# Flamingo block with a selective scan: the causal convolution moved from VectorE into the input projection on TensorE

**Profile.** How to read it: one execution, slowest core, us unless ns; L and a number is a source line. 1 busy time by engine, 2 the same in 40 slices (tenths; PEclk the granted TensorE clock), 3 DMA queues, 4 the chain that set the end, 5 groups by cost and what they waited for, 6 DMA issues and landing times. The chain is left out here.

```text
span 247.0 us, 2768 instructions
## 1 busy us (share of the span) xinstructions
PE 196.9 (80%) x864; PEld 97.5 (39%) x864; DVE 181.6 (74%) x287; ACT 131.9 (53%) x288; POOL 124.6 (50%) x109
## 2 busy tenths in 40 slices
PE   2657980598358799939998579999949999988994
PEld 1223840152001244514454234555513555555662
DVE  0699669979999997995677997565989938631514
ACT  2568692589244588542566842465677342352332
POOL 0105533469439477827685977459499730102000
PEclk9995996578555569995999755999976799999999
DMA  7700467113310304000005031000000000000000
GB/s 208 244 0 19 120 155 304 44 45 84 86 42 0 85 3 127 0 3 3 0 1 149 0 98 53 0 0 0 21 3 23 1 0 3 21 0 21 0 24 21
DMA packets 17214, 12.42 MB, mean 50 GB/s; under 512 B 1736, under 2 KB 16560, under 8 KB 17072
## 3 DMA queue, kind: packets, MB, share of 16 engines
q1 hardware_dynamic: 15872, 11.14, 15.1%
q10 hardware_dynamic: 1328, 1.10, 1.5%
HBM read 8.03 MB, written 4.19 MB: 49 GB/s over the span
## 5 line engine op out<-in xcount | busy, mean ns | idle before, releaser
L493 POOL TENSOR_TENSOR state<-state,c_rep 128x1024 f32<-128x1024 f32 x31 | 74.8, 2414 | 49.0 <-DVE state L751 48.8
L751 DVE TENSOR_TENSOR_SCAN state<-da,du_ps 128x512 f32<-128x512 f32 x64 | 77.3, 1208 | 0.0
L980 PE MATMUL work<-ew,xnt 128*128 128x256 f32 x256 | 77.0, 426 | 0.0
L535 ACT ACTIVATE da<-delta_ps,a_neg 128x256 f32<-128x256 f32 x128 | 53.1, 471 | 29.8 <-PE delta_ps L899 27.0
L636 ACT ACTIVATE relus<-work,mask 128x256 f32<-128x256 f32 x64 | 30.1, 474 | 58.5 <-PE work L980 51.3
L742 DVE TENSOR_TENSOR du_ps<-du_ps,b_rep 128x512 f32<-128x512 f32 x64 | 43.8, 684 | 22.3 <-PE du_ps L899 17.7
L899 PE MATMUL du_ps<-stack,spread 96*128 96x512 bf16 x60 | 28.9, 482 | 30.9 <-DVE state L751 27.2
L980 PEld LDWEIGHTS work<-ew,xnt 128*128 128x128 f32 x256 | 45.8, 199 | 12.2 <-issue 1.1
L899 PE MATMUL delta_ps<-stack,spread 96*128 96x512 bf16 x60 | 28.9, 482 | 0.0
L899 PEld LDWEIGHTS du_ps<-stack,spread 96*128 96x128 bf16 x60 | 6.6, 110 | 50.1 <-DVE state L751 42.8
L939 PE MATMUL y_ps<-state,gather 128*32 128x256 f32 x256 | 25.5, 480 | 0.3 <-DVE state L863 0.3
(11 more groups left out here) (89 smaller groups left out, 206.2 us busy)
## 6 DMA issues: line engine op xcount, KB each, us to landing
turn<-parts SPq DMA_DIRECT2D x9, 256.0 KB, 2.6
stack<-turn SPq DMA_DIRECT2D x18, 128.0 KB, 2.9
ew<-ew_in SPq DMA_DIRECT2D x1, 2048.0 KB, 9.2
xs<-x_in ACTq DMA_DIRECT2D x1, 1024.0 KB, 9.9
out<-x SPq DMA_DIRECT2D x8, 128.0 KB, 1.7
turn<-parts SPq DMA_DIRECT2D x6, 128.0 KB, 1.9
stack<-turn SPq DMA_DIRECT2D x12, 64.0 KB, 2.0
ctx<-ctxt SPq DMA_DIRECT2D x2, 256.0 KB, 4.7
```

The source lines that it names most:

```text
L493: nc.gpsimd.tensor_tensor(strips, strips, c_wide, ALU.mult).then_inc(scaled, 1)
L535: ins = nc.scalar.activation(da[:, m % DA_RING, cols], delta_ps[:, m % 2, cols], ACT.Exp, scale=a_neg[:, at:at + 1])
L751: nc.vector.tensor_tensor_scan(state[:, m // NU % RING, cols], da[:, m % DA_RING, :], du_ps[:, m % DU_RING, :], 0.0, ALU.mult, ALU.add).th ...
L980: ins = nc.tensor.matmul(ps, xnt[:, b, t, k, :], ew[:, k, cols], start=False, stop=(k == 1))
```

**Starting point.**

- time, median of 3 runs: 249.41 us (246.58 to 251.55)
- the profiled execution's own time, and its span: 248.83 us, 247.0 us
- mean granted TensorE clock in it: 0.827
- busy: PE, DVE: 196.9 us (80%), 181.6 us (74%)
- busy: ACT, POOL: 131.9 us (53%), 124.6 us (50%)

**Task.**

```
# ctx_1024 (4, 256, 128), x (4, 256, 256); DI = 256 channels, DC = 4 taps, 16 states a channel; per element:
x   = einsum('ed,bld->bel', in_proj_w, ctx)             # 128 -> 256
xc  = causal depthwise conv of x over l, DC taps (conv_w)
u   = silu(xc + conv_b)
x_dbl = einsum('ke,bel->bkl', x_proj_w, u)              # -> dt_lo (8), Bm (16), Cm (16)
delta = softplus(dt_proj_w @ dt_lo + dt_proj_b);  A = -exp(A_log)
state_t = state_(t-1) * exp(delta_t A) + delta_t u_t B_t;   y_t = state_t . C_t
y   = (y + D * u) * silu(layernorm(x))
x1  = x + tanh(g_xattn) * y^T
out = x1 + tanh(g_ffn) * mean of the 2 chosen of 8 experts relu(layernorm(x1) @ expert_w + expert_b)
```

**Change tried.** The weights of the input projection are multiplied by each tap on DVE (taps loaded as rows broadcast to all partitions), and the convolution becomes four matmuls, each on columns shifted by one position more, that add up in PSUM. Before the first bank this is done for element 0 alone; elements 1 to 3 have theirs in banks 0 to 13 of element 0's scan, where silu is made of two exponentials and a logarithm on ACT and a multiplication on DVE. D*u is added by PE, as a matmul with a diagonal matrix, into y_ps, so that the gate has one DVE operation instead of three. Three steps instead of two are spread directly, the states are summed two steps behind instead of three, the experts of an element are spread over 13 banks from the 10th instead of 10 banks from the 12th, the matmul of the expert bias takes 128 rows (zeros but for three) instead of 3, and PE starts with 34 matmuls of ones.

```diff
-DIRECT = 2
-SUM_LAG = 3
+DIRECT = 3
+SUM_LAG = 2
+WARM = 34
...
-FIRST = (("dt_lo", 0), ("b_rep", 0), ("dt0", 0), ("dt1", 0), ("c_rep", 0), ("dt_lo", 1), ("b_rep", 1))
-
-
-PREPARE = (("dt_lo", -26), ("b_rep", -25), ("c_rep", -24), ("dt0", -22), ("dt1", -22), ("soft", -20), ("delta", -19),
-           ("high", -18), ("rest", -17), ("mid", -12), ("low", -9))
-PREPARE_1 = (("c_rep", 0), ("dt0", 0), ("dt1", 0), ("soft", 0), ("delta", 3), ("high", 4), ("rest", 5), ("mid", 7),
-             ("low", 8))
+FIRST = (("dt_lo", 0), ("dt0", 0), ("dt1", 0), ("b_rep", 0))
+
+
+PREPARE = (("dt_lo", -20), ("b_rep", -19), ("c_rep", -18), ("dt0", -18), ("dt1", -18), ("soft", -16), ("delta", -15),
+           ("high", -14), ("rest", -13), ("mid", -10), ("low", -8))
+PREPARE_1 = (("dt_lo", 3), ("b_rep", 3), ("c_rep", 4), ("dt0", 4), ("dt1", 4), ("soft", 5), ("delta", 6), ("high", 7),
+             ("rest", 7), ("mid", 9), ("low", 9))
+
+INPUT = {1: ((0, 0), 1, 2), 2: ((6, 7), 8, 9), 3: ((10, 11), 12, 13)}
 
 Z_AT = (("z_exp", 6), ("z", 13))
 
-FINISH = (("gate", 4), ("yt", 5), ("residual", 5), ("normalize", 7), ("xt", 8), ("logits", 11), ("choose", 11))
-UNITS_FROM = 12
-UNITS_IN = 10
+FINISH = (("gate", 3), ("yt", 4), ("residual", 4), ("normalize", 6), ("xt", 7), ("logits", 9), ("choose", 9))
+UNITS_FROM = 10
+UNITS_IN = 13
 FINISH_LAG = 4
 
-AHEAD = (("yt", 5), ("residual", 1), ("normalize", 3), ("xt", 0), ("logits", 2), ("choose", 1))
+AHEAD = (("yt", 3), ("residual", 1), ("normalize", 2), ("xt", 0), ("logits", 1), ("choose", 1))
...
+    at[0].append(("c_rep", 0))
+    for b, (halves, sigmoid, activate) in INPUT.items():
+        for h, bank in enumerate(halves):
+            at[bank].append(("in", b, h))
+        at[sigmoid].append(("sigmoid", b))
+        at[activate].append(("u", b))
...
-        eb_rows = sb("eb_rows", [PARTS, NE * DI], BF16)
-        ones = sb("ones", [PARTS, P], BF16)
-        conv = sb("conv", [P, H, NB * L])
+        eb_rows = sb("eb_rows", [P, NE * DI], BF16)
+        ones = sb("ones", [P, P], BF16)
+        minus_cb = sb("minus_cb", [P, H])
+        sig = sb("sig", [P, H, L])
...
-        yd = ctx[:, 0:H * L].rearrange("p (h l) -> p h l", h=H)
-        yz = ctx[:, H * L:2 * H * L].rearrange("p (h l) -> p h l", h=H)
+        yz = sb("yz", [P, H, L])
+        skip = sb("skip", [P, H, P])
...
+        def await_u(eng, b):
+
+            if b:
+                for h in range(H):
+                    await_read(eng, "in", b, h)
+            else:
+                eng.wait_ge(u_first, H)
...
-            for q in range(NB // PAIR):
-                cols = slice(q * PAIR * L, (q + 1) * PAIR * L)
-                sp.dma_start(ctx[:, cols], ctxt[:, cols]).then_inc(ld_ctx[q], 16)
+            for tap in reversed(range(DC)):
+                sp.dma_start(taps[:, tap, :], taps_in[tap:tap + 1, :].broadcast_to([P, DI])).then_inc(ld_taps[tap], 16)
+                if tap == DC - 1:
+                    sp.dma_start(ctx[:, 0:L], ctxt[:, 0:L]).then_inc(ld_ctx[0], 16)
             sp.dma_start(w_xp[:], xpt).then_inc(ld_xp, 16)
             sp.dma_start(w_dt[:], dtwt).then_inc(ld_xp, 16)
+            sp.dma_start(direct[:], direct_in).then_inc(ld_direct, 16)
+            sp.dma_start(ctx[:, L:], ctxt[:, L:]).then_inc(ld_ctx[1], 16)
             sp.dma_start(spread[:], pick_in).then_inc(ld_sel, 16)
             sp.dma_start(gather[:], gather_in).then_inc(ld_sel, 16)
-            sp.dma_start(direct[:], direct_in).then_inc(ld_direct, 16)
             sp.dma_start(ident[:], ident_in).then_inc(ld_sel, 16)
...
+            nc.gpsimd.memset(eb_rows[:], 0.0).then_inc(eb_cleared, 1)
...
-            act.dma_start(xs[:], x_in.rearrange("b (h p) l -> p (b h) l", p=P)).then_inc(ld_x, 16)
+            for q in range(2):
+                pair = slice(q * PAIR, (q + 1) * PAIR)
+                act.dma_start(xs[:, pair], x_in[pair].rearrange("b (h p) l -> p (b h) l", p=P)).then_inc(ld_x[q], 16)
...
-            def activate_u(b):
-                act.wait_ge(conv_done, H * (b // PAIR + 1))
-                nc.scalar.activation(u[:, b], conv[:, :, b * L:(b + 1) * L], ACT.Silu).then_inc(u_done, 1)
+            def first_u():
+                for h in range(H):
+                    act.wait_ge(in_ready, h + 1)
+                    nc.scalar.activation(u[:, 0, h, :], du_ps[:, h, 0:L], ACT.Silu, bias=v("conv_b", h)).then_inc(
+                        u_first, 1)
+
+            def exp_in(b, h):
+                ps = await_slot(act, "in", b, h)
+                if h == 0 and b == 1:
+                    act.wait_ge(cb_made, 1)
+                if h == 0 and b > 1:
+                    await_u(act, b - 1)
+                nc.scalar.activation(sig[:, h, :], ps, ACT.Exp, bias=minus_cb[:, h:h + 1], scale=-1.0).then_inc(
+                    sig_exped, 1)
+
+            def sigmoid(b):
+                act.wait_ge(sig_exped, H * b)
+                nc.scalar.activation(sig[:], sig[:], ACT.Ln, bias=1.0).then_inc(sig_lned, 1)
+                act.wait_ge(sig_lned, b)
+                nc.scalar.activation(sig[:], sig[:], ACT.Exp, scale=-1.0).then_inc(sig_done, 1)
...
-            activate_u(0)
-            activate_u(1)
-            run["dt_lo"](0)
-            run["b_rep"](0)
-            activate_u(2)
-            activate_u(3)
+            first_u()
             nc.scalar.preload_act_table_set("natural_log_exp_and_others")
             nc.scalar.activation(a_exp[:], v("a_log"), ACT.Exp).then_inc(a_exped, 1)
             for n, hs in enumerate(halves_of(0)):
                 run[f"dt{n}"](0)
                 soften_exp(0, n, hs)
-            for name in ("c_rep",):
-                run[name](0)
+            run["b_rep"](0)
             act.wait_ge(a_made, 1)
+            exp_delta(0)
             high(0, 0)
-            run["dt_lo"](1)
+            exp_delta(1)
             mid(0, 0)
             high(0, 1)
-            exp_delta(0)
-            run["b_rep"](1)
             mid(0, 1)
-            for m in range(1, ACT_AHEAD):
-                exp_delta(m)
+            act.wait_ge(ld_sel, 48)
+            for h in range(H):
+                nc.scalar.activation(skip[:, h, :], ident[:], ACT.Copy, scale=v("d", h)).then_inc(skip_made, 1)
...
-            def convolve(q):
-
-                cols = slice(q * PAIR * L, (q + 1) * PAIR * L)
-                step_of = [0] * H
-                for lag in range(1, DC):
-                    for h in range(H):
-                        ps = in_bank(q, h).rearrange("p (b l) -> p b l", b=PAIR)
-                        acc = conv[:, h, cols].rearrange("p (b l) -> p b l", b=PAIR)
-                        if lag == 1:
-                            dve.wait_ge(tap_done, H * q + h + 1)
-                        else:
-
-                            dve.wait_ge(dve_step, step_of[h])
-                        ins = nc.vector.scalar_tensor_tensor(
-                            out=acc[:, :, lag:], in0=ps[:, :, :L - lag], scalar=v("conv_w", h * DC + DC - 1 - lag),
-                            in1=acc[:, :, lag:], op0=ALU.mult, op1=ALU.add)
-                        if lag < DC - 1:
-                            steps[0] += 1
-                            step_of[h] = steps[0]
-                            ins.then_inc(dve_step, 1)
-                        else:
-                            ins.then_inc(conv_done, 1)
+            def activate_u(b):
+
+                dve.wait_ge(sig_done, b)
+                for h in range(H):
+                    ps = await_slot(dve, "in", b, h)
+                    nc.vector.scalar_tensor_tensor(out=u[:, b, h, :], in0=ps, scalar=v("conv_b", h), in1=sig[:, h, :],
+                                                   op0=ALU.add, op1=ALU.mult).then_inc(free_of("in", b, h), 1)
...
-                    ins = nc.vector.scalar_tensor_tensor(out=yd[:, h, :], in0=u[:, b, h, :], scalar=v("d", h),
-                                                         in1=y_ps[:, h, :], op0=ALU.mult, op1=ALU.add)
-                ins.then_inc(y_read, 1)
-                dve.wait_ge(y_read, b + 1)
                 dve.wait_ge(z_gated, b + 1)
-                nc.vector.tensor_tensor(yz[:], yd[:], gate_z[:, b % 2], ALU.mult).then_inc(yz_done, 1)
+                nc.vector.tensor_tensor(yz[:], y_ps[:], gate_z[:, b % 2], ALU.mult).then_inc(yz_done, 1)
...
-            convolve(0)
-            convolve(1)
-
-            dve.wait_ge(ld_x, 16)
-            for t in range(NB * H):
-                last = nc.vector.bn_stats(stats[:, t, :], xs[:, t // H, t % H, :])
-            link(last)
+            dve.wait_ge(ld_w, 16)
+            for tap in reversed(range(DC)):
+                dve.wait_ge(ld_taps[tap], 16)
+                nc.vector.tensor_tensor(w_tap[:, tap, :], w_in[:], taps[:, tap, :], ALU.mult).then_inc(tap_scaled, 1)
+
+            dve.wait_ge(ld_vec, 16)
+            nc.vector.tensor_scalar(minus_cb[:], v("conv_b"), -1.0, None, ALU.mult).then_inc(cb_made, 1)
+
+            def stats_of_x(q):
+                dve.wait_ge(ld_x[q], 16)
```

(123 more changed lines are left out.)

**Forecast.** DVE was taken to bound the start and element 0, PE to be fuller later and alone to set the end. Sum: 249.4 - 7.5 (head) + 4.5 (element 0) - 3 (elements 1 to 3) - 1.3 (tail) = 242.1 us; range 235 to 249.5.

**Effect.** The edit cost 5.5% of the run time.

The changed kernel takes 260.12 us (median of 4 runs, 258.45 to 260.49) against 248.0 us for the kernel before in the same comparison: ratio 1.0546, 95% interval 1.0496 to 1.0596. It is slower by 5.5%. The ratio is taken over the fast runs of both kernels alone and so is not the quotient of the two medians; the kernel before ran between 246.6 and 251.6 us, its traced execution at 248.8 us, so that differences of 1 or 2 us between two traces mean little.

The account below looks back on a forecast made before the run.

Parts of the forecast that it names:

- spreading the experts over 13 banks instead of 10: Scans of elements 1 to 3: should return part of DVE's 16 us wait for du_ps, 3 us gained net.
- 7.5 us gained in the head: Head: twelve DVE convolution steps go, first scan no longer waits for all four inputs, moving from 29.15 to near 21.5 us.
- 4.5 us given back behind it: Element 0's scan: takes up the moved convolution work; PE has slack but order is fixed and DVE full; 4.5 us lost.
- the third step that is spread directly: Element 0's scan: two more direct banks, eight f32 matmuls for four bf16 ones, 4.2 us of PE.
- D*u cost next to nothing: Elements 1 to 3: D*u costs PE six matmuls, 3.2 us, and takes 2.6 us from DVE.
- The tail was to gain 1.3 us by one unit less: Tail after the last scan: 24 expert units instead of 25, 1.27 us each, 1.3 us gained.
- a rival: Element 0: PE becomes the limit, 11 us lost, D*u's 3.2 us not returned; about 255 us; slower given 0.13.
- the even order returns nothing: Part of the rival: the even order on PE returns nothing of the 3.2 us that D*u costs.

**Why the prediction was wrong.**

Forecast was 242 us, range 235 to 249.5; measured was 260.1 us, slower by 5.5%.

**The main cause is the new order of the sums, the gate and the experts on PE.** The prediction counted it as a gain: spreading the experts over 13 banks instead of 10 was to return part of the 16 us in which DVE waits for du_ps, 3 us net. This is the step that failed, in size and in sign. Put alone into the kernel before, the order makes it slower by 5.4% (261.4 us), and DVE's wait for du_ps over the whole run is 22.5 us, against 22.3 us before: nothing was returned. With the order of before put back, the changed kernel takes 244.1 us, 16 us less (ratio to the kernel before 0.989, with an interval of 0.974 to 1.004). The prediction read DVE's waiting as a matter of how PE's work is spread, and looked at no dependence of the steps that moved.

The traces show two places where the order costs. The first is in the scans. The transposes of the normalized x1 (xn) stand in PE's fixed order where ACT has not yet made xn: before the last scan PE waits 7.6 us for it in the changed kernel and 0.5 us with the order put back, and what stands behind waits too. At the longest of these waits the next scan comes 4.75 us after the one before it, where 1.7 us is usual without a wait:

```profile
98.81 0.63 ACT L597 ACTIVATE gate_z<-gate_z 128x512 f32<-128x512 f32 x1
99.04 0.19 POOL L470 TENSOR_SCALAR bias<-mean_rstd 128x2 f32<-128x2 f32 x1
99.09 1.21 DVE L767 TENSOR_TENSOR_SCAN state<-da,du_ps 128x512 f32<-128x512 f32 x1
...
99.47 0.63 ACT L599 ACTIVATE gate_z<-gate_z 128x512 f32<-128x512 f32 x1
100.01 1.04 ACT L646 ACTIVATE parts<-vals_rest 128x1024 bf16<-128x1024 f32 x1
100.95 1.08 ACT L655 ACTIVATE xn<-x,bias,rstd 128x256 f32<-128x256 f32 x2
...
101.59 1.18 PE L999 MATMUL work<-ident,xn 128*128 128x128 f32 x4 [3.34 <-ACT xn L655]
...
103.84 1.21 DVE L767 TENSOR_TENSOR_SCAN state<-da,du_ps 128x512 f32<-128x512 f32 x1
```

ACT does not idle here. Scale and bias, which GpSimd makes for xn, are there 0.7 to 1.7 us before ACT begins it, at all three of these waits; ACT is still at the gate made from x (z_norm and gate_z, 3 us), which the schedule keeps in bank 6, and the new order puts xn into this same bank, where it had been in bank 7. That this bank is what costs is read from the trace and the schedule and was not tried apart.

The second place is the tail. The first half of element 2's experts now ends before the last scan, so that DVE sums it (2.5 us) ahead of the last product of state and C. PE waits 3.7 us for that product (0.6 us with the order put back), the granted clock of the next 5 us is 0.50, and expert units there take 1.9 us instead of 0.97 us:

```profile
215.78 0.67 DVE L831 TENSOR_TENSOR relus<-relus 128x512 f32<-128x512 f32 x1
...
218.33 1.22 DVE L887 TENSOR_TENSOR state<-state,c_rep 128x1024 f32<-128x1024 f32 x1
...
219.60 1.08 PE L982 MATMUL y_ps<-state,gather 128*32 128x256 f32 x8 [3.67 <-DVE state L887]
...
220.80 1.91 PE L1023 MATMUL work<-ew,xnt 128*128 128x256 f32 x4
```

Which of the five constants of the order weighs most was not tried.

**The rest of the change loses too, and one part of it hides this.** With the order of before, the changed kernel takes 244.1 us. The kernel before, given nothing but the bias matmul of 128 rows, takes 232.1 us in the same comparison. So without the order and the bias the change, the convolution on PE with it, still costs 12 us net, where the prediction had 7.5 us gained in the head and 4.5 us given back behind it.

**The head was to gain 7.5 us and gained 1.15 us**, no more than the first scan of one and the same head differs between executions (28.0 to 30.7 us in three traces with the convolution of before in the head). The term that was missing is the arrival of the weights: the sum had the products with the taps and the matmuls, and nothing for the loads. The taps, four loads broadcast to all partitions, landed at 9.8 us, PE could go on with their products at 10.3 us, and the seven matmuls from there took 0.68 us each. With the taps left out the eight matmuls began at 4.4 us and took 0.46 us each, the first scan came at 22.1 us, near the 21.5 us of the prediction, and the kernel took 253.8 us: some 6 us are lost here.

**Element 0's scan was to give back 4.5 us; the convolution of elements 1 to 3 gave back 7.** With it left out the kernel took 253.1 us, and the stretch from the first to the 21st scan fell from 61.1 to 53.9 us. The mechanism was right (a fixed order, a full DVE), the size too small: DVE's own work there grew by 1.3 us, but its waiting for du_ps grew from 5.1 to 12.8 us. With one projection of element 1 moved a bank later, the wait moved in the one execution traced and did not go; the times of that kernel lie too far apart to say more. Of the 11 us by which this stretch grew, 3.8 us remain without the convolution. Their cause is open; the third step that is spread directly (4.2 us of PE in the prediction) was not tried alone.

**D*u cost next to nothing**, as the prediction had it: with it back on DVE the ratio was 1.058 (1.050 to 1.066), not told apart from 1.055.

**The tail was to gain 1.3 us by one unit less and became 0.8 us longer.** Two large effects nearly cancel here. The order alone lengthens the tail of the kernel before by 8.1 us. The bias matmul of 128 rows, which the prediction's sum leaves out without a reason, shortens an expert unit of the tail from 1.27 to 0.97 us: with 3 rows again the tail of the changed kernel is 6.2 us longer (50.0 us), with 128 rows alone that of the kernel before 6.1 us shorter. Of the whole kernel it takes more: with 3 rows again the changed kernel took 269.1 us; with 128 rows alone the kernel before took 232.1 us (ratio 0.940). So the change holds one part that gains 8 to 15 us by the ratios, and hides with it that its other parts lose more than the 5.5% that were measured.

The prediction named a rival: PE becomes the limit of element 0 at two thirds of its full clock, 11 us are lost there, and the even order returns nothing; 255 us. The stretch of element 0 did grow by 11.0 us, but not in this way. PE was busy 45.7 of its 61.1 us, at a granted clock of 0.88, and a third of the growth stayed with the convolution left out; that the number came out is in part luck. That the order returns nothing was right, but the rival too had no loss for it.

**What to carry to other kernels.**

When a change moves many steps of a fixed schedule, every step that is moved earlier has to be checked against the engine that feeds it, and against what else that engine has to do at that place; an engine that runs in order passes the wait on to everything behind it. A sum that comes out near zero for a stretch can be two large effects that cancel, so parts that look like side matters (here the rows of a bias matmul) deserve a run alone: here that part alone made the fastest kernel of all, 232.1 us. A load that gates the first matmul belongs in the sum with its landing time, not only with the time of the operation that uses it.

**What the runs showed of the hardware.**

A bf16 matmul of 3 rows between f32 matmuls of 128 rows is dear, although its own work is small: padded with zeros to 128 rows the group of three takes 0.97 us instead of 1.27 us, both for the bias (0.11 instead of 0.21 us to the next) and for the two f32 matmuls that follow it (0.86 instead of 1.06 us). This was seen in both kernels and in both directions. The Trainium skill, page "TensorEngine Tiling (Array Packing)", section "Key Properties", says that changing the tiling mode, not just the tile, drains TensorE. The 0.3 us would fit a cost at each change of the number of rows; that 3 rows count as another mode, and that it is the drain, no run here shows.

PE's granted clock fell to the lower of its two levels after a stretch with little work: in the 4.9 us behind the last scan of the changed kernel PE was busy 0.64 us, the granted clock of the 5 us behind them was 0.50, and units took 1.9 us. With the order put back PE's longest wait in the tail was 1.5 us, and the granted clock of the tail stayed at 1.00, the upper level. In the head the matmuls of the convolution took 0.46 us each where, with the taps left out, they came right behind the matmuls of ones, and 0.68 us in the changed kernel, where PE had been idle for 3.2 us before the first of them. The profile gives a granted clock of 1.00 for both stretches, so that it does not explain the difference; no kernel without the matmuls of ones was run.
